# Splitting one more expert chunk, and moving low halves and rotations, in a Flamingo block on eight cores

## The diff under test

The chunk moe1_2 (the last mixture's third expert chunk) leaves the list of plain chunks: ScalarE splits it after moe1_1, at the end of self attention, and GpSimd makes its low part in two halves, the first before the reciprocal root for the mixture's rows, the second after moe1_1's low part. VectorE makes the second half of moe1_1's low part only after that root. The low part of moe0_1 moves from VectorE to GpSimd, ahead of xkv's. The fillers ahead of the first transposes are 6, not 8. In self attention the rotation of q3 stands ahead of the maxima of slot 3, `keys_lo(2)` is in slot 6, not 7, and `phi(1)` stands ahead of the exponentials of its slot.

```diff
-WHOLE = [... "dense0", "dense3", "moe1_2", "moe1_4", "moe1_7", "moe1_11"]
+WHOLE = [... "dense0", "dense3", "moe1_4", "moe1_7", "moe1_11"]
-LO_POOL = ["xkv", "xq", ..., "shared"]
+LO_POOL = ["moe0_1", "xkv", "xq", ..., "shared", "moe1_2"]
-SPLIT_LATE = ["dense1", "moe1_0", "moe1_1"]
+SPLIT_LATE = ["dense1", "moe1_0", "moe1_1", "moe1_2"]
-BUSY_ROWS = 8
+BUSY_ROWS = 6
 # GpSimd
                 .then_inc(s["route_e"], 1)
+            split_lo("moe0_1")
             split_lo("xkv")
...
             split_lo("shared")
+            pool.wait_ge(s["whi_half"], 1 + SPLIT_LATE.index("moe1_2"))
+            c = columns(CHUNK["moe1_2"], 0)
+            pool.tensor_tensor(part(CHUNK["moe1_2"], 1)[:, c], raw_chunk(CHUNK["moe1_2"])[:, c],
+                               f32(part(CHUNK["moe1_2"], 0))[:, c], ALU.subtract)
             rstd(st[:, 3, OWN:T])
+            wait_split(pool, "moe1_1")
+            split_lo("moe1_2", (1,))
 # ScalarE
+                if slot == 4:
+                    phi(1)
                 if slot > 1:
                     exponentials(slot - 1)
...
-                if slot >= LAG_T:
+                if slot >= LAG_T and slot != 4:
                     phi(slot - LAG_T)
...
             split_hi("moe1_1", (0, 1))
+            split_hi("moe1_2", (0, 1))
             act.wait_ge(s["res_ready"], 1)
 # VectorE
+                if slot == 3:
+                    rotate(ROPE.index("q3"))
                 maxima(slot)
...
-                if q is not None and slot > 1:
+                if q is not None and slot > 3:
                     rotate(ROPE.index(f"q{q}"))
...
-                if slot == K2_AT + 6:
+                if slot == K2_AT + 5:
                     keys_lo(2)
...
-            split_lo("moe1_1", (0, 1))
+            split_lo("moe1_1", (0,))
...
             dve.tensor_scalar(mix[:, 0:1], st[:, 3, OWN:T], -1.0, None, ALU.mult).then_inc(s["scale_ready"], 1)
+            split_lo("moe1_1", (1,))
             choice1()
```

More of the change, by code:

```diff
@@ L64 @@
 PLAIN_VALUES = 2
-WHOLE = [CHUNK[k] for k in ("dense0", "dense3", "moe1_2", "moe1_4", "moe1_7", "moe1_11")] + \
+WHOLE = [CHUNK[k] for k in ("dense0", "dense3", "moe1_4", "moe1_7", "moe1_11")] + \
         [CHUNK[f"o{_i}"] for _i in range(PLAIN_OUT)]
@@ L97 @@
 LO_POOL = [CHUNK[k] for k in (
-    "xkv", "xq", "xo", "k", "v", "q0", "q1", "q2", "q3", "q4", "q5", "q6", "o6", "shared")]
+    "moe0_1", "xkv", "xq", "xo", "k", "v", "q0", "q1", "q2", "q3", "q4", "q5", "q6", "o6", "shared", "moe1_2")]
 LO = []
@@ L160 @@
 BUSY_CONTEXT, BUSY_ROWS, BUSY_PRODUCTS, BUSY_CROSS, BUSY_SELF, BUSY_OWN, BUSY_OTHER, BUSY_SCORES, BUSY_MIXTURE, BUSY_ROUTER = \
-    3, 8, 4, (4, 2), 3, 6, 7, 3, 3, 7
+    3, 6, 4, (4, 2), 3, 6, 7, 3, 3, 7
 TABLES = 2 * S + 2 * P + XB + 5 * KT + 2
```

## The computation

```python
x = x + tanh(g_xattn[0]) * (0.6 * sigmoid(si + sj + b) + 0.4 * layernorm(x))     # si, sj from ctx
x = x + tanh(g_ffn[0])   * rms(dense(h) + mixture0(h))      # dense 256->1024->256; 8 experts, top 2, width 128
x = x + tanh(g_xattn[1]) * cross_attention(layernorm(x), ctx_512)                # 16 heads of 16
# the last step, h = rmsnorm(layernorm(x)):
q, k, v = h @ Wq, h @ Wk, h @ Wv                            # 32 query heads, 4 key heads, of 128; rotated q, k
o = softmax(causal(q k^T / sqrt(128))) v @ Wo               # self attention
t = rmsnorm(resid + o)
w = normalised top 8 of sigmoid(t @ Wr) + bias              # over 32 experts
moe = sum_e w_e * (silu(t @ Wg_e) * (t @ Wu_e)) @ Wd_e      # width 128
x = x + tanh(g_ffn[1]) * (resid + o + moe + shared(t))
```

## The kernel as it stood

| what | value |
|---|---|
| median of 3 runs | 215.89 us (215.78 to 216.48) |
| profiled execution, its own time | 215.99 us |
| its span, slowest core (all cores) | 214.2 us (212.9 to 214.2) |
| TensorE busy | 199.5 us, 93% |
| VectorE busy | 159.4 us, 74% |
| ScalarE busy | 145.2 us, 68% |
| GpSimd busy | 76.1 us, 36% |
| granted TensorE clock, mean | 1.000 on the core shown |

### Its profile

One profiled execution on the slowest core, in us unless ns is written; L12 is line 12 of the kernel. 1 busy time (PEld: TensorE's weight loads), 2 busy tenths in 40 slices (PEclk: granted clock), 3 DMA queues, 4 the chain that ended last, 5 costly groups with the idle time before them and its releaser, 6 DMA issues.

```text
span 214.2 us, 3743 instructions; the slowest of 8 cores (212.9 to 214.2 us)
## 1 busy us (share of the span) xinstructions
PE 199.5 (93%) x1180; PEld 160.3 (75%) x1180; DVE 159.4 (74%) x482; ACT 145.2 (68%) x362; POOL 76.1 (36%) x66
## 2 busy tenths in 40 slices
PE   0798998999999999999999899999999999999994
PEld 0445866878777899978787696899988666877883
DVE  1886779846859556977779958967869589797952
ACT  3367868675859998744267695866966595959630
POOL 7220050382221996018518965376570100000000
PEclk9999999999999999999999999999999999999999
DMA  3689999700779520002006944435040899910000
GB/s 80 230 289 268 273 346 338 294 7 0 239 216 263 185 84 3 0 0 97 5 0 192 305 164 151 148 108 189 2 147 5 282 306 312 348 77 0 0 2 28
DMA packets 8996, 32.04 MB, mean 150 GB/s; under 512 B 2320, under 2 KB 2832, under 8 KB 8976
## 3 DMA queue, kind: packets, MB, share of 16 engines
q1 hardware_dynamic: 8976, 31.79, 45.8%
HBM read 31.66 MB, written 0.13 MB: 148 GB/s over the span
## 4 chain that ended last, share of the span: by engine, by line
PE 61%; DVE 13%; DMA 9%; ACT 7%; SPq 4%; issue 3%; POOL 1%; ACTq 0%; DVEq 0%
PE banks L691 28%; DMA w_raw<-in_weights 9%; PE banks L914 4%; PE banks L1041 4%; PE banks L695 3%; PE banks L754 3%; PE banks L897 3%; PE banks L992 3%; DVE w_raw_r L1132 2%; PE banks L774 2%; PE banks L696 2%; PE banks L782 2%; PE banks L1021 2%; ACT w_hi L434 1%; SPq L326 1%
## 5 line engine op out<-in xcount | busy, mean ns | idle before, releaser
L434 ACT ACTIVATE w_hi<-w_raw 128x768 fp32r<-128x768 f32 (+3 forms) x46 | 38.2, 869 | 2.6 <-DMA w_raw<-in_weights 2.6
L358 POOL TENSOR_TENSOR w_raw_r<-w_raw,w_hi 128x1024 fp32r<-128x1024 f32 (+2 forms) x16 | 32.4, 2045 | 15.1 <-ACT w_hi L434 15.1
L1132 DVE TENSOR_TENSOR w_raw_r<-w_raw,w_hi 128x768 fp32r<-128x768 f32 (+1 forms) x29 | 27.4, 981 | 3.5 <-ACT w_hi L434 3.4
L1389 DVE CUSTOM_DVE_ANT_0 work<-banks,tables 128x256 f32<-128x256 f32 (+1 forms) x64 | 22.0, 386 | 8.4 <-PE banks L696 4.4
L501 ACT ACTIVATE silu_out<-banks,st 128x256 f32<-128x256 f32 (+1 forms) x33 | 15.5, 469 | 18.3 <-PE banks L691 14.1
L691 PE MATMUL banks<-work_r 128*128 128x256 f32 (+1 forms) x132 | 24.7, 326 | 0.8 <-issue 0.5
L351 POOL TENSOR_TENSOR st<-st,neg_half 128x1 f32<-128x1 f32 x16 | 8.8, 550 | 42.4 <-DVE st L1094 42.4
L691 PEld LDWEIGHTS banks<-work_r 128*128 128x128 f32 x132 | 19.3, 189 | 4.1 <-issue 2.1
L423 ACT ACTIVATE work_r<-banks 128x512 fp32r<-128x512 f32 (+1 forms) x29 | 16.6, 586 | 7.3 <-PE banks L992 3.1
L1248 DVE SCALAR_TENSOR_TENSOR hidden<-silu_out,wexp,banks 128x128 f32<-128x128 f32 x48 | 14.5, 344 | 8.6 <-ACT silu_out L501 7.2
L400 POOL TENSOR_TENSOR work<-work 128x512 f32<-128x512 f32 x16 | 16.7, 1042 | 7.7 <-DVE work L1492 7.5
(11 more groups left out here) (224 smaller groups left out, 537.9 us busy)
## 6 DMA issues: line engine op xcount, KB each, us to landing
w_raw<-in_weights SPq DMA_DIRECT2D x18, 768.0 KB, 8.3
w_raw<-in_weights SPq DMA_DIRECT2D x20, 512.0 KB, 8.0
work<-in_weights SPq DMA_DIRECT2D x6, 768.0 KB, 12.9
w_raw<-in_weights SPq DMA_DIRECT2D x2, 384.0 KB, 16.5
tables<-in_tables SPq DMA_DIRECT2D x1, 576.0 KB, 18.8
on_all<-in_on_all SPq DMA_DIRECT2D x1, 404.0 KB, 16.8
x<-in_x SPq DMA_DIRECT2D x1, 256.0 KB, 4.3
work<-in_ctx SPq DMA_DIRECT2D x1, 128.0 KB, 2.2
```

Of the source, the lines that this page charges most:

```text
L358: ins = pool.tensor_tensor(part(j, 1)[:, c], raw_chunk(j)[:, c], f32(part(j, 0))[:, c], ALU.subtract)
L434: ins = act.activation(part(j, 0)[:, c], raw_chunk(j)[:, c], ACT.Copy)
L1132: ins = dve.tensor_tensor(part(j, 1)[:, c], raw_chunk(j)[:, c], f32(part(j, 0))[:, c], ALU.subtract)
L1389: return dve.tensor_tensor_reduce(dst, src, mask, -1.0, SENTINEL, ALU.add, ALU.min, least)
```

## Measured

The kernel needs nearly the same time, 0.45% less.

| | before | after |
|---|---|---|
| median | 216.20 us (7 runs) | 215.35 us (7 runs) |
| ratio after to before | | 0.9955, 95% interval 0.9934 to 0.9976 |
| span of the core shown | 214.2 us (core 2) | 213.1 us (core 0) |
| mean of the spans of the eight cores | 213.46 us | 212.28 us |

The seven runs include slow ones of over 235 us, one before and two after; without them the medians are 216.18 and 215.17 us, and the ratio is made of those alone.

What follows compares the result with a forecast made beforehand. No single engine was taken to bound the kernel for long: TensorE is busy 93% of the span, its few waits can be won. Terms 0.75 + 0.45 + 0.3 + 0.15 = 1.65 us off 215.89 gave 214.2 us, range 213.2 to 215.3.

Steps and rivals of the forecast that it cites:

- 0.75 us in the first mixture: First mixture, transposes of hidden: with moe0_1's low halves on GpSimd, hidden waits only for ScalarE's silu, about 0.75 us sooner.
- 0.45 us by the rotation of q3 ahead of the maxima: Self attention: most of TensorE's 0.62 us wait for the rotation of q3 goes, about 0.45 us.
- 0.3 us by keys_lo(2) one slot sooner: Self attention: keys' low parts for group 2 and 3 end just before their scores; one slot sooner gives about 0.3 us.
- 0.15 us in the last mixture: Last mixture: splitting moe1_2 mostly lengthens the wait for moe1_3's low halves; about 0.15 us of the down projection stays.
- Nothing from the two opening fillers: Opening: dropping two fillers brings nothing, as ScalarE waits 1.98 us for a weight DMA whose landing doesn't move.
- The strongest way to a slower kernel: Extra split before the router delays the root, later maxima(3) the exponentials, moe0_1 comes late: some 2 us, 216.4 us.

## Looking back

### Why the prediction was right in direction and wrong in size

The main cause of the measured gain is self attention. The kernel went from 216.20 to 215.35 us (ratio 0.9955, 0.9934 to 0.9976), and the kernel before with the three reordered attention steps alone has a ratio of 0.9949 (0.9928 to 0.9971). The stage from the first maxima to the residual sum went from 57.56 to 56.47 us, on all cores alike: TensorE no longer waits 0.62 us for the rotation of q3 and 0.50 us for the keys' low part.

- **0.75 us in the first mixture, by moving moe0_1's low part to GpSimd: this is the step that failed.** The first 107 us gained nothing (107.58 us before, 107.74 after), and the step itself became longer: from the hidden before it to this one 3.56 us before and 4.00 after, on the mean of the cores. It was right that VectorE's 1.82 us of copy stood ahead of hidden (the activation's product, which TensorE transposes). It was wrong that hidden would then wait only for silu: the routing weights stand between, and their first instruction, 0.16 us by itself, took 2.47 us on most cores, ending with GpSimd's 3.50 us copy. The prediction asked only whether GpSimd would be done in time for TensorE (it was), and not what its copy does to VectorE beside it. Shown by two runs. With the copy back on VectorE the instruction took 0.16 us, the step 3.56 us, and the kernel was at least as fast, ratio 0.9940 (0.9917 to 0.9963). With the weights made a step sooner and the copy held until they were done, the instruction took 0.16 us, TensorE's wait of up to 1.46 us went, and the mean span fell from 212.28 to 211.31 us. The time was 213.64 us, ratio 0.9871 (0.9836 to 0.9906); a part of that ratio is a lower clock that most runs of the kernel before had beside it and these four had not. The Trainium skill, "SBUF — State Buffer", section "Who interferes with whom", says that a VectorE instruction with two SBUF inputs contends with a GpSimd instruction that reads SBUF, that the pair is taken for the whole instruction, and that the order of issue decides who waits. The traces agree: 2.47 us beside the copy and 0.16 us without it, and the instructions beside the same copy with an operand in PSUM kept their 0.48 and 0.42 us.
- **0.45 us by the rotation of q3 ahead of the maxima.** The wait of 0.62 us did go. Measured is about 0.3 us, together with the step that the prediction gave no term, `phi(1)` ahead of the exponentials: with keys_lo(2) moved alone the stage took 56.78 us, with the two other steps as well 56.47 us. The transposes behind the queries now wait for GpSimd's sum of the rotation, which ends at 119.49 us, after a weight copy in its queue.
- **0.3 us by keys_lo(2) one slot sooner.** The mechanism was right and the term too small: with the keys' low part moved alone, self attention took 0.78 us less (57.56 to 56.78 us), and the ratio was 0.9978 (0.9957 to 0.9999). The prediction gave no working for its 0.3. The wait was 0.50 us, and the six products behind the wait added 0.95 us to the chain, and 0.71 us where there was none.
- **0.15 us in the last mixture.** Right as far as it can be told: 48.14 us before, 47.98 after, where cores of one kernel differ by up to 0.3. The split chunk's products took 1.37 us instead of 1.72, and this went into the wait for the next chunk's low part, 0.26 us before and 0.60 after, as forecast. GpSimd's root did start later, 1.50 us after the residual sum instead of 1.23, but from that sum to the next chunk's first product it was 10.93 us in both. The split was not tried alone.
- **Nothing from the two opening fillers.** Not tried alone. On the cores shown the first mixture's first products started 0.47 us sooner (13.37 us instead of 13.84), but ScalarE still waited 2.05 us for a weight landing after, and GpSimd's last routing instruction started at 26.16 us on the mean of the cores, against 26.26 before.

In sum: forecast 0.75 + 0.45 + 0.3 + 0.15 = 1.65 us. By the medians of the stages, -0.16 + 0.31 + 0.78 + 0.16 = 1.09 us, against 0.97 us in the times. The attention terms came out 0.34 us larger than forecast, which hid a part of the miss of 0.91 us in the first mixture: that the total came so near the range, 0.05 us above it, was luck. The strongest way to a slower kernel, with late copies and exponentials, did not come: moe0_1's low part was ready at 34.48 us, ahead of its products.

### What to carry to other kernels

Before moving a copy within SBUF to GpSimd, list what VectorE runs during it: each instruction there with both inputs in SBUF may stand until the copy ends, and a tiny one on the critical path is the worst (0.16 us became 2.47). Put those instructions ahead of the copy, and hold the copy back until they are done. Here this took away a hold-up of 0.44 us and left a gain of about 0.3 us by the copy on GpSimd; the first stage as a whole was 1.0 us shorter, and about 0.2 us of this its cores were ahead already before the edit. And where a chain has an operation with free time in an earlier slot, look there first: one `keys_lo` moved by one slot gave 0.78 us by the traces, more than all the rest of the change. And when a stage's start varies by 1 us between cores, compare intervals that begin just ahead of the edit, and not times from the start.

### What the runs showed of the hardware that was not expected

- A VectorE instruction that is held up by GpSimd is counted as busy, not idle: the first routing-weight instruction is shown with 2.47 us of work and no wait before it. VectorE's busy time rose from 159.4 to 160.8 us with 1.82 us of work taken off it: 2.31 us came from this hold-up, and 0.77 us from keys_lo(2), which took 1.45 us beside GpSimd's sum and 0.68 us before. A too long mean of a short operation is the sign to look for.
- A wait of TensorE cost more than its own length: six products of 128 x 256 added 0.95 us to the chain behind a wait of 0.50 us, and 0.71 us when they followed other products, at a granted clock of 1.00 for the stretch. The loss was 0.50 + 0.24 = 0.74 us.
- In the profiles of three kernels on one chip, two cores each had a granted TensorE clock of 0.81 for 15.1 us in the first mixture, from about 33 us on. It made the way from the transposes to the first maxima 1.7 us longer (74.4 against 72.7 us). The clock's mean over the whole execution, 0.984 to 0.987, hardly shows it, and such means stand in most runs of these kernels and of the kernel before on that chip.
